# The order of work at four phase boundaries of a fused two-layer kernel

### Which function is being tuned?

```python
xn = _layernorm(x, axis=-1)
x = x + L0_attn(xn) + L0_ffn(xn)
xn = _layernorm(x, axis=-1)
x = x + L1_attn(xn) + L1_ffn(xn)

def L0_attn(x):                          # 16 heads, and 64 "splats"
    q, k, v = x @ Wq, x @ Wk, x @ Wv     # softmax attention over 512 tokens -> std_out
    d2 = maximum(x2 + s2 - 2.0 * einsum('bnd,sd->bns', x, splat_positions), 0.0)
    infl = exp(-0.5 * d2 / (scales * scales)) * abs(splat_importance)
    gathered = einsum('bns,bnd->bsd', infl, x) / total
    dec = ((relu(gathered @ We + be) @ Wt[s]) + bt) @ Wd + bd
    flow = einsum('bns,bsd->bnd', infl, dec) * sigmoid(x @ Wg + bg)
    return (0.6 * std_out + 0.4 * flow) @ Wo

def L0_ffn(x): ...                       # 8 experts, one per token, 512 tokens each at most

def L1_attn(x):
    xn1 = layernorm(x)
    V, gamma = ...                       # two projections of xn1
    d = complex(V + 2.0, -gamma)
    a, b = cf_scan(d), reversed cf_scan  # a_i = d_i - 1 / a_(i-1): a chain over 512 tokens
    G = 1.0 / (a + b - d)
    x = x + [G.real, G.imag] @ w_bk + b_bk
    q, k, v = layernorm(x) @ w_qkv + b_qkv
    x = x + hebbian(q, k, v, gamma) @ w_out + b_out    # decaying linear attention, 8 heads of 64
    return x + gelu(layernorm(x) @ w_ff1 + b_ff1) @ w_ff2 + b_ff2

def L1_ffn(x): ...                       # 8 gated experts, two per token
```

### Which lines change?

Four places get another order.

- First phase: ScalarE copies the turned splat positions before it normalizes batch 0, VectorE squares them at once, and VectorE takes the moments of batch 1 after the table arithmetic instead of before it. GpSimd writes its index rows before the power of batch 1.
- Second phase: the loads of the two splat tables count on a semaphore of their own, so the first products wait for the turned rows, and only the flow product ("f") for the tables.
- Second experts: storing, reloading and turning the continued fraction, and the addition of its columns to the first batch, each come one tile sooner; the first batch's moments come one tile ahead of its norm.
- Last phase: VectorE adds the columns to batch 1, takes its moments and norms it before it adds the bias to the values of batch 0 and weighs the first scores.

```diff
@@ phase_norm_route0, gpsimd
                 power(0)
-                power(1)
                 for tile, pattern, first, down in ((wgt, [[-1, E]], E, 0), ...
                     Q.iota(tile[:, :], pattern=pattern, base=first, channel_multiplier=down,
                            allow_small_or_imprecise_dtypes=True).then_inc(rows_const, 1)
+                power(1)
                 pool.wait_ge(tables_ready, 1)
@@ phase_norm_route0, scalar
-                normed(0)
                 act.wait_ge(spl_turned, 1)
                 A(RW[:, :, 0:S], tp[:, 1, :, 0:S], ACT.Copy, scale=-2.0).then_inc(spl_ready, 1)
+                normed(0)
@@ phase_norm_route0, vector
                 moments(0)
                 scales(0)
-                moments(1)
                 ve.wait_ge(w_in, 16 * NW)
                 ve.wait_ge(spl_ready, 1)
+                V.tensor_tensor(sqs[:, :, :], RW[:, :, 0:S], RW[:, :, 0:S], ALU.mult).then_inc(sq_ready, 1)
                 link(V.tensor_scalar(srow[:, 2, :], srow[:, 0, :], -1.0, 1e-6, ALU.mult, ALU.max))
-                V.tensor_tensor(sqs[:, :, :], RW[:, :, 0:S], RW[:, :, 0:S], ALU.mult).then_inc(sq_ready, 1)
...
                 ve.wait_ge(norms_done, 1)
                 V.tensor_scalar(srow[:, 4, :], gap[:, 0:S], 0.25, None, ALU.mult).then_inc(tables_ready, 1)
+                moments(1)
                 ve.wait_ge(tables_ready, 1)
@@ phase_attention0_experts0, sync and tensor
                     sp.dma_start(xnTb[:, :, :], T["xnT"][b]).then_inc(in_loaded, 16)
-                    sp.dma_start(inflb[:, :], T["inflT"][b]).then_inc(in_loaded, 16)
-                    sp.dma_start(decb[:, :], T["dec"][b]).then_inc(in_loaded, 16)
+                    sp.dma_start(inflb[:, :], T["inflT"][b]).then_inc(splats_loaded, 16)
+                    sp.dma_start(decb[:, :], T["dec"][b]).then_inc(splats_loaded, 16)
...
                         if kind == "q" and n == 0:
-                            pe.wait_ge(in_loaded, 48 * (b + 2))
+                            pe.wait_ge(in_loaded, 16 * (b + 2))
...
                     elif kind == "f":
+                        pe.wait_ge(splats_loaded, 32 * (b + 2))
                         mm = M(out, decb[:, n * P:(n + 1) * P], inflb[:, :], start=True, stop=True)
@@ phase_experts1_scan
-        TURN_F, FB, ADD_F = NS - 4, NS - 2, NS - 2
+        TURN_F, FB = NS - 5, NS - 3
...
-                    if i == NS - 3:
+                    if i == NS - 4:
                         pool.wait_ge(z_ready, 1)
...
-                    if i == NS - 2:
+                    if i == NS - 3:
                         pool.wait_ge(z_out, 64)
...
-                def first_norm():
+                def first_moments():
                     for j in range(J):
                         la = V.bn_stats(stats0[:, j, :], tile(j))
...
                     V.tensor_scalar(rv0[:, 0, :], mv0[:, :, 1], 1e-5, None, ALU.add).then_inc(var0_ready, 1)
+
+                def first_norm():
                     ve.wait_ge(rs0_ready, 1)
...
                     product(i)
-                    if i == NS - 2:
+                    if i == NS - 3:
                         green_columns()
                         first_green()
+                    if i == NS - 2:
+                        first_moments()
                     if i == NS - 1:
                         first_norm()
@@ phase_attention1, vector
                 ve.wait_ge(w_low, 2)
-                for kind, n in shares(-1, 0):
-                    share(kind, -1, n)
-                decayed(0)
                 for k in range(2):
                     add_green(1, k)
                 moments(1, range(J))
                 variance()
-                wait_filled(ve, place["t2", -1, 1])
                 normed("xh2", 1)
+                for kind, n in shares(-1, 0):
+                    share(kind, -1, n)
+                decayed(0)
```

More of the change, by code:

```diff
@@ L688, in phase_attention0_experts0 @@
         nbg_ready, ones_ready, vones_ready = (sem(n) for n in ("nbg_ready", "ones_ready", "vones_ready"))
+        splats_loaded = sem("splats_loaded")
         in_loaded, W1_in, W2_in, xe_in = sem("in_loaded"), sem("W1_in"), sem("W2_in"), sem("xe_in")
```

### Where does the old version spend its time?

How to read it: one execution, slowest core, us unless ns; L and a number is a source line. 1 busy time by engine, 2 the same in 40 slices (tenths; PEclk the granted TensorE clock), 3 DMA queues, 4 the chain that set the end, 5 groups by cost and what they waited for, 6 DMA issues and landing times. The chain is left out here.

```text
span 2178.5 us, 27853 instructions
## 1 busy us (share of the span) xinstructions
PE 1989.8 (91%) x8864; PEld 1114.1 (51%) x8864; DVE 1300.6 (60%) x3992; ACT 774.8 (36%) x1403; POOL 411.5 (19%) x387
## 2 busy tenths in 40 slices
PE   7878999999999999876499999998899999999997
PEld 5734444444444444345255566664346555555556
DVE  6544555646465655673788888863555555554453
ACT  5123444445444444421233333333122332332322
POOL 2121000000001000521422221122122321321221
PEclk9788999999999999955699999999999999999998
DMA  9263232322223231328311111112001001010010
GB/s 296 76 181 101 74 108 63 116 87 89 92 92 127 77 98 30 98 100 292 94 53 44 44 44 49 44 45 60 15 5 44 20 30 39 20 37 28 20 39 29
DMA packets 108493, 163.40 MB, mean 75 GB/s; under 512 B 21304, under 2 KB 69400, under 8 KB 108232
## 3 DMA queue, kind: packets, MB, share of 16 engines
q1 hardware_dynamic: 90040, 114.50, 16.5%
q0 software_dynamic: 14096, 43.01, 6.5%
q10 hardware_dynamic: 4224, 4.19, 0.7%
HBM read 108.14 MB, written 52.97 MB: 74 GB/s over the span
## 5 line engine op out<-in xcount | busy, mean ns | idle before, releaser
L1028 DVE TENSOR_REDUCE nm<-MX 128x2 f32<-128x1024 f32 x256 | 312.9, 1222 | 281.6 <-PE MX L912 281.1
L828 ACT ACTIVATE PT<-EX 128x512 f32<-128x512 f32 x512 | 277.6, 596 | 100.9 <-PE EX L900 98.7
L1671 PE MATMUL gp<-gate,xT 128*128 x568 | 258.0, 597 | 0.6 <-ACT xT L1617 0.6
L2189 DVE TENSOR_TENSOR pm<-S,wd 128x512 f32<-128x512 f32 (+3 forms) x256 | 113.7, 486 | 156.6 <-PE S L2060 156.3
L1671 PEld LDWEIGHTS gp<-gate,xT 128*128 128x128 f32 x568 | 103.5, 192 | 104.2 <-issue 104.2
L900 PEld LDWEIGHTS EX<-Qs,Ks 50*128 50x128 f32 x512 | 49.4, 190 | 186.3 <-issue 90.2
L925 PE MATMUL AV<-PT,V 128*32 128x512 f32 x1024 | 143.0, 633 | 0.3 <-ACT OT L863 0.3
L900 PE MATMUL EX<-Qs,Ks 50*128 50x512 f32 x512 | 132.7, 515 | 9.6 <-DMA Qs<-nmp 5.0
L1679 PE MATMUL yp<-lin,hidT 128*128 x568 | 134.5, 380 | 2.8 <-ACT hidT L1634 2.8
L912 PE MATMUL MX<-Ks,Qs 48*128 48x512 f32 x512 | 117.2, 452 | 17.1 <-DVE nm L1028 17.0
L960 PE MATMUL WB<-xeT,W 128*128 128x512 f32 x256 | 126.4, 627 | 5.1 <-DVEq L1051 4.3
(11 more groups left out here) (386 smaller groups left out, 3330.5 us busy)
## 6 DMA issues: line engine op xcount, KB each, us to landing
W<-in_W POOLq DMA_DIRECT2D x16, 1024.0 KB, 6.9
scratch_parts<-parts SPq DMA_DIRECT2D x32, 512.0 KB, 3.7
Qs<-scratch_parts SPq DMA_DIRECT2D x192, 64.0 KB, 2.2
Ks<-scratch_parts SPq DMA_DIRECT2D x192, 64.0 KB, 2.2
scratch_ys<-ysb SPq DMA_DIRECT2D x71, 128.0 KB, 1.7
gate<-in_gate SPq DMA_DIRECT2D x16, 512.0 KB, 12.1
x_all<-in_x SPq DMA_DIRECT2D x8, 512.0 KB, 9.0
Wt<-in_Wt SPq DMA_DIRECT2D x8, 512.0 KB, 6.3
```

The costliest lines, as they stand in the source:

```text
L828: A(PT[:, t % 2, 2 * p + e, :], EX[:, (4 * t + 2 * p + e) % 3, :], ACT.Exp).then_inc(e_done, 1)
L1028: v.tensor_reduce(nm[:, g % 2, :, s], MX[:, :, :], AX.X, ALU.max, negate=True).then_inc(max_taken, 1)
L1671: mm = M(gp[:, g, :], xT[:, c, :], gate[:, c, ds(e, 1), g * HID:(g + 1) * HID].squeeze(1), start=(c == 0), stop=(c == C - 1))
L2189: V.tensor_tensor(pm[:, t % 2, e, 0:n], S[:, (2 * t + e) % 3, 0:n], weights(b, c), ALU.mult).then_inc(p_ready, 1)
```

### What were the times without the change?

| | us |
|---|---|
| median of 3 executions | 2176.49 |
| lowest and highest of them | 2169.01, 2177.78 |
| the profiled execution's own time | 2180.22 |
| its span in the trace | 2178.5 |
| TensorE (PE) busy | 1989.8 (91%) |
| VectorE (DVE) busy | 1300.6 (60%) |
| ScalarE (ACT) busy | 774.8 (36%) |
| GpSimd (POOL) busy | 411.5 (19%) |

### What was predicted before the run?

TensorE, busy 91% of the span, was taken to bound the kernel. The terms 0.9 + 1.1 + 0 + 4.7 = 6.7 us (0.3%) brought 2176.5 to 2169.8 us, range 2162 to 2176.

### Faster or slower?

About level: a run takes 0.42% less time than it did.

The changed kernel takes 2167.01 us (median of 17 executions, 2160.58 to 2170.19). The kernel before, timed beside it, takes 2176.49 us (17 executions, 2169.01 to 2181.59). The ratio is 0.9958, 95% interval 0.9947 to 0.9969: by it 9.1 us less, between 6.7 and 11.5 (the medians differ by 9.5). The measured time lies inside the forecast range and within half a per cent of the time before, but 9.1 us is more than the 6.7 us that the sum gave.

What follows compares the result with a forecast made beforehand.

Steps and rivals of the forecast that it cites:

- First phase: forecast 0.9 us: Start of first phase: batch 0's transposes come about 1.8 us forward, batch 1's norm moves from 16.84 to about 15.9 us.
- Second phase: forecast 1.1 us: Second phase's first product: released by the turned rows, landing about 1.2 us sooner than the splat table; 1.1 us gained.
- End of the second experts: forecast 0: Columns hold TensorE's transposes about 0.7 us and give back its 0.77 us wait; last tile's store still ends the phase.
- Last phase: forecast 4.7 us: TensorE's 7.73 us idle before batch 1's norm: value additions slip 2.9 us, transposes start near 1537.4; 4.7 us gained.
- The strongest way to the other side: VectorE, stuck behind GpSimd's queue, holds value additions 8 us longer; last phase loses 3 us, experts' end 0.7; about 2178 us.

### Why the forecast held, and which of its steps did not

The time fell by 9.1 us (0.42%; interval 6.7 to 11.5), the forecast was 6.7. The main cause is the last phase: with its new order alone the kernel took 0.9979 of the time before (0.9965 to 0.9992), and the phase from its first transposes to the end took 668.3 us instead of 673.5, 5.2 us less. Then come 2.67 us at the end of the second experts. In the first phase 1.2 us and in the second 0.4 us are seen at the place itself, but not at the end of the phase. That the time came out near the forecast is in part luck: the forecast had 1.1 us for a gain of which nothing stayed, and nothing for one of 2.67 us.

**First phase: forecast 0.9 us to the phase's end, measured 1.2 to the norm of batch 1.** The step was that the transposes of batch 0 come sooner and that the norm of batch 1, now behind the table arithmetic, gives part of it back. From the turn of the splats to the norm of batch 1, four traces with the old order show 7.68 to 7.87 us and three with the new one 6.57 and 6.58. The mechanism was right and the size a little small. The 1.78 us between the traces before and after would have misled: 0.68 of it was a load that landed sooner. That the gain is carried through to the phase's end is not shown: from the norm of batch 1 to the issue of the second phase's first load it is 91.2 to 93.6 us in the traces with the old order, and 91.2, 91.2 and 96.8 in those with the new one.

**Second phase: forecast 1.1 us, measured 0.4 at the first product and nothing behind it. This step failed.** The forecast took 3.8 us as the landing of the turned rows and 4.1 us as that of the table issued 0.9 us behind, and read the difference as the gain. But before, the three loads counted on one semaphore, and a landing in the profile is the sixteenth count on it. Once the rows had a semaphore of their own, their landing read 4.5 to 4.6 us in three traces (3.7 to 3.8 in the four with the shared one), and their product started 4.77 us after the issue (4.67 and 4.77 in the other two kernels with it), against 4.95 to 5.20 with the shared one. So the 3.8 was not the rows' landing. The Trainium skill, in "DMA: Bandwidth & Descriptors", section "Why a DMA increments its semaphore by 16 and not by 1", says that with two DMAs in flight on one semaphore the first threshold can be reached by counts of the second; this case's 3.8 and 4.6 us agree.

Nor did the 0.4 us stay. The first key product, eight products on, began 10.99 us after the issue before and 11.05 in the changed kernel (10.92 to 11.38 in the four traces with the shared semaphore, 10.95 to 11.32 in the three others). Of the kernel before, and of the changed one, where the load was issued at 109.67 and at 106.25 us:

```profile
120.66 3.60 PE L938 MATMUL WB<-xnTb,Wk 128*128 128x512 f32 x8
```

```profile
117.30 3.60 PE L939 MATMUL WB<-xnTb,Wk 128*128 128x512 f32 x8
```

The granted clock was 0.50 under the first products in both (114.85 to 119 us before, 111 to 115 after) and full from some 10 us after the issue on. The products that began sooner ran longer at the lower clock: the first eight took 6.44 us instead of 5.97.

**End of the second experts: forecast 0, measured 2.67 us. This step failed.** What it said of TensorE came true: the columns, one tile sooner, held its transposes for 0.55 us, and the last output product began as far ahead as the tiles before it had been (it started at 1491.73 instead of 1495.98, 4.25 us, and the gates of the last tile but one at 1478.25 instead of 1482.47, 4.22 us). What failed was the premise that the phase ends with the last tile's store "as before". Before, it ended with GpSimd's drain, which began only with the power of the first norm at 1496.6, and ended at 1503.9, when the store had been through for 2.6 us (SyncE's drain at 1501.3). The power is one operation of 1.04 us that looks harmless beside TensorE's last 2 us product. With that one operation left out of the kernel before (batch 0 was scaled by its variance instead) and nothing else moved, the last phase started 5.63 us after the last output product began instead of 8.30, exactly as in the changed kernel. With GpSimd held in the changed kernel until the last output product was done, it was 8.95 us. Both ways the start follows the drain.

**Last phase: forecast 4.7 us, measured 5.2, of which the reckoned step gave 3.2.** The step was that TensorE's idle 7.73 us go, and that the value products, whose banks VectorE frees, wait in exchange for GpSimd's bias addition, the power and the norm. That mechanism is what the trace shows: VectorE was free for the value additions 26.6 us after the phase's first transposes (26.1 reckoned; 22.2 before), TensorE waited 3.49 us for the values' banks, and the transposes of batch 1 came 33.8 us after the first ones (33.1 reckoned; 35.7 and 34.2 in the two other kernels with this order, 37.4 to 38.3 with the old one). In the mean they came 3.2 us sooner, not 4.7. One of its sums was off as well: it let the value additions slip by 2.9 us from 1526.5 to 1530.4, which is 3.9; they slipped by 4.3, and the 2.9 stands nearer to TensorE's wait of 3.49. In the kernel with this order alone the 35.7 us came from the value products behind the wait, of which eight took 5.40 us instead of 3.70, with the granted clock at 0.50 in the midst of them.

The half microsecond that was missed in VectorE's freedom goes with a collision: the addition of the columns, 3.37 us before, took 5.14, and GpSimd's decay products beside it 3.92 instead of 3.32 us. These 0.6 us put off GpSimd's bias addition, which ended 24.1 us after the first transposes (23.5 reckoned), and the power behind it.

```profile
1512.99 5.14 DVE L2175 SCALAR_TENSOR_TENSOR y_all<-wbk,gcol,y_all 128x256 f32<-128x256 f32 x8
...
1515.21 3.92 POOL L1955 TENSOR_TENSOR wd<-wd,decay_mask 128x512 f32<-128x512 f32 x4 [4.79 <-ACT wd L1990]
```

The Trainium skill, in "SBUF — State Buffer", section "Who interferes with whom", says that a VectorE instruction with two SBUF inputs contends with a GpSimd instruction that reads SBUF; here both became longer, so the trace agrees.

The other 2.0 us came back since the idle time had a second price. Of the kernel before, in stretches around the wait (us, busy time of each engine, and then the granted clock of TensorE):

```profile
1530.00:1535.00 5.00, 3.51 (x12) 0.98 (x10) 3.54 (x7) 0.00 (x0) 0.00 (x0) 1.00 0.00 0
1536.00:1541.00 5.00, 0.00 (x0) 0.00 (x0) 3.66 (x15) 0.00 (x0) 1.05 (x1) 0.50 0.00 0
1541.00:1546.00 5.00, 3.91 (x12) 1.51 (x12) 4.45 (x9) 0.78 (x1) 2.35 (x1) 0.50 0.00 0
1547.00:1552.00 5.00, 5.00 (x20) 1.94 (x16) 1.31 (x4) 0.93 (x2) 0.00 (x0) 1.00 0.45 138
```

and of the changed kernel over the same work:

```profile
1526.00:1531.00 5.00, 4.15 (x14) 1.36 (x12) 2.67 (x4) 0.00 (x0) 0.45 (x1) 1.00 0.00 0
1531.00:1536.00 5.00, 5.00 (x28) 2.33 (x27) 3.45 (x10) 1.56 (x2) 0.00 (x0) 1.00 0.08 32
```

Before, TensorE fell idle at 1534.4, the granted clock stood at 0.50 (the lower level, 1.2 GHz) while it waited, and was still there when work came back: the four products of the first values took 1.98 us, against 1.08 at full clock after the change.

```profile
1543.11 1.98 PE L2073 MATMUL PO<-pm,x_all 128*64 128x512 f32 x4
```

```profile
1531.71 1.08 PE L2079 MATMUL PO<-pm,x_all 128*64 128x512 f32 x4
```

From batch 1's transposes to the second value product it is 4.7 to 4.9 us in the four traces with the old order and 2.8 us in the three with the new one. In none of the seven traces does TensorE stand idle between the two, so these 2.0 us are the length of its own products at the lower clock; VectorE's differences, 2.66 us long before and 1.26 after, did not hold it. The prediction priced the idle time alone.

**The strongest way to the other side** was that VectorE, waiting for a power stuck in GpSimd's queue, holds the value additions for 8 us more than reckoned. It did not, they came 0.5 us later than reckoned: GpSimd's queue let the power go as soon as its bias addition ended (the addition ends at 1521.44, the power starts at 1521.54).

**The sum.** At the four places together 9.4 us are found, where 6.7 were forecast: 2.67 more at the barrier, 0.5 in the last phase and 0.3 in the first, less 0.7 in the second. The last phase and the barrier, whose gains reach the kernel's end, make 7.9 us of it, inside the measured 6.7 to 11.5. Whether the remaining 1.2 us between 7.9 and 9.1 is the first phase's gain or scatter stays open.

### What carries over to other kernels?

At a barrier, ask each engine when its drain begins and ends, and do not stop at its last busy instruction: here a 1 us operation of GpSimd at the very end cost 6.4 us behind it, and set the start of the next phase although the last store had been done for 2.6 us. Where loads share a semaphore, their separate landings cannot be read from the profile, and what a finer wait would give is not their difference. Follow a gain to the products behind it: 0.4 us won ahead of TensorE's first products were gone eight products later, when more of these had run at the lower clock. A wait of TensorE costs its length and, where the granted clock falls in it, the slower products behind it too.

### What did the runs show of the hardware?

GpSimd's drain at the end of the second experts took 7.30 us when it was issued under a running operation, and 6.36 us when GpSimd had been idle, while VectorE's took 0.010 and SyncE's 0.007 us. It was not the same everywhere. At the end of the first phase, where GpSimd issues no gathers, the same instruction took 1.64 us, in the kernel before as in the changed one, and ended 0.07 us after GpSimd's last operation (1.53 us from 86.14). At the end of the second phase it took 7.74 us, but the operation under which it was issued ran for 4.83 us of them, so it ended 2.9 us after GpSimd's last work. Of the first phase in the kernel before:

```profile
L266 POOLq DRAIN  x1: 1641/1641/1641, 86.1 to 86.1; - x1
```

Whether the gathers make the difference was not tried.
